# Fourier stage: TensorE's depthwise taps as single products among the returning blocks, and one ACT tap of the second channel block moved to TensorE

## Chip, cores and metric

The program runs on one core of one Trainium2 chip. The metric is the device time of one execution in microseconds (us). The core's engines are TensorE (PE; its weight loads are PEld), VectorE (DVE), ScalarE (ACT), GpSimd (POOL) and SyncE (SP, which issues the loads and stores here). Each engine works through its own list in order and waits on semaphores that the others raise.

## What is computed

Four layers on `x` of shape (2, 64, 256, 256), each `x = x + layer(group_norm(x))`. The third, the Fourier layer, is the one the change touches:

```
x  = einsum('bchw,oc->bohw', x, w_in)            # 64 -> 384 channels
xf = rfft2(8x8 patches of x) * fft_filter
x  = irfft2(xf)                                  # back to 384 x 256 x 256
x  = conv3x3_depthwise(x, w_dw, padding=1)       # 9 taps per channel
x1, x2 = split(x, 2, channels)
x  = gelu(x1) * x2                               # 192 channels
return einsum('bchw,oc->bohw', x, w_out)         # 192 -> 64
```

The other layers are a nine-tap weighting, two Mamba blocks (more than half of the span) and an 8x8 DCT. They stay as they are.

## The kernel before

**Tiles and slots.** `fft_layer` goes through the picture in 32 tile rows (`r`) of 8 lines, in each row first image `b = 0`, then image `b = 1`. One image of one row is a slot `s = 2r + b`, 64 in all. The 384 channels are three blocks (`oc`) of 128 partitions, the 8 lines two halves (`h`) of 4. A half of a block, 128 x 1024 elements, is a unit `u = 3h + oc`, six to a slot. Slots with `b = 0` (even) carry on top the transposes and transforms that prepare the next tile row; odd slots do not.

**The nine taps of a unit** are shared out: the first `N_PE[oc]` run on TensorE as products with a diagonal matrix (`diag`) into one of two PSUM buffers `p_c` (`conv`, L1582), each in two products of 512 columns (i = 0, 1). The next run on ACT as scaled copies into `ta` (L1709). The last five (`ND`) run on DVE (L1810): each adds one tap to `p_c`, the fifth writes `acc` in SBUF. POOL then adds the `ta` to `acc`, one instruction per ACT tap (`sums`, L1910). ACT makes the gelu (L1719, L1720), POOL the gate (L1915, L1919), TensorE the projection (L1590, L1592), DVE the residual and statistics.

**The slot ahead.** While a slot's taps run, TensorE prepares the next slot: for each of 8 pairs `p` a widening (`widen`, L1556, into the only `p_fr`), which DVE filters into one of two `v` (L1816); for each of 16 blocks `j` a product that brings it back (`from_freq`, L1565, into the only `p_i`), which ACT copies to its place in `zb` (`place`, L1688). In even slots four transposes (`turn`, L1535; ACT copies to `ht`) and four transforms (`to_freq`, L1545; ACT copies to `ft`) come in between.

**What sets the order** is a table of 24 ticks for TensorE and ACT: widening p at tick 2p + 1, block j back at tick j + 3 and placed at tick j + 4 on ACT, transposes at ticks 7, 11, 15, 19, transforms at 9, 13, 17, 21, the projections of the slot before at 1 and 4, the products of unit u at tick 4(u - 1) + 1, those of unit 0 of the next slot at tick 21. DVE has a table of 30 taps with filters ahead of taps 3, 5, 8, 10, 13, 15, 18 and 20. `conv` waits until DVE is done with the unit before last (its `p_c` buffer); ACT's copies of a transpose or a transform stand ahead of the next `place`.

Of the kernel before, what the change touches and what calls it, by code (L numbers as in the profile page):

```python
# [1340 lines left out]
def fft_layer(nc, dram, bn2, bn3, H, W):  # L1341
# [4 lines left out]
    NS = 2 * NR  # L1346
# [3 lines left out]
    NJ = T // 128  # L1350
    NP = NJ // 2
    OC = 3
    HR = 4
    UC = HR * W
    WP = W + 2
    TAPS = [(dy, dx) for dy in range(3) for dx in range(3)]
    N_PE = (1, 1, 2)
    ND = 5
    T_PE = [TAPS[:n] for n in N_PE]
    T_ACT = [TAPS[n:9 - ND] for n in N_PE]  # L1360
    T_DVE = TAPS[9 - ND:]
    NA = max(len(t) for t in T_ACT)
    NG = NJ // 4
    with ExitStack() as ctx:
        def sb(name, shape, dt=FP32):
            return ctx.enter_context(nc.sbuf_tensor(name, shape, dt))

        def ps(name, cols):
            return ctx.enter_context(nc.psum_tensor(name, [128, cols], FP32))

        def sem(name):
            return ctx.enter_context(nc.semaphore(name))
# [8 lines left out]
        w_dw = sb("w_dw", [128, OC, 9])  # L1381
        diag = sb("diag", [128, OC, max(N_PE), 128])
        raw = sb("raw", [128, T])
# [4 lines left out]
        zb = [sb(f"zb{b}", [128, OC, P8 + 2, WP]) for b in range(2)]  # L1388
# [8 lines left out]
        p_c = [ps(f"p_c{i}", UC) for i in range(2)]  # L1397
# [14 lines left out]
        zi_done = sem("z_placed")  # L1412
        carried = sem("rows_carried")
        edge = sem("row_below_cleared")
        pc_ps = sem("pe_tap")
        t_done = sem("act_taps")
        tapped = sem("dve_tap")
# [10 lines left out]
        def U(s, u):  # L1428
            return s * 6 + u if s < NS else NS * 6 + (s - NS) * 3 + u
# [20 lines left out]
        def odd(s, u):  # L1450
            return U(s, u) % 2

        def ahead(eng, sem_, value):

            if value > 0:
                eng.wait_ge(sem_, value)

        def rows_of(s):
            return HR if s < NS else 1

        LOW, HIGH = slice(0, 64), slice(64, 128)
        TICKS = 24
        CONV_AT = {4 * (u - 1) + 1: u for u in range(1, 6)}
        NEXT_AT = 21
        PROJECT_AT = (1, 4)
        WIDEN_AT = {2 * p + 1: p for p in range(NP)}
# [56 lines left out]
        def _(pe):  # L1523
# [36 lines left out]
            def from_freq(s, j):  # L1560
                pe.wait_ge(v_done, s * NP + (j // 2 + 1))
                ahead(pe, zi_done, s * NJ + j)
                for oc in range(OC):
                    c = slice(oc * 128, (oc + 1) * 128)
                    last = nc.tensor.matmul(p_i[:, c], v[j // 2 % 2][:, j % 2, c], basis[:, 1, :], start=True, stop=True)  # L1565
                last.then_inc(i_ps, 1)

            def conv(s, b, u):

                h, oc = u // OC, u % OC  # L1570
                if u == 0:
                    if s < NS:
                        pe.wait_ge(zi_done, s * NJ + NJ)
                    else:
                        pe.wait_ge(edge, s - NS + 1)
                ahead(pe, tapped, (U(s, u) - 1) * ND)
                n = 2 if rows_of(s) == HR else 1
                for i in range(n):
                    rows = min(2, rows_of(s))
                    for t, (dy, dx) in enumerate(T_PE[oc]):  # L1580
                        y = h * HR + 2 * i + dy
                        last = nc.tensor.matmul(p_c[odd(s, u)][:, i * 512:i * 512 + rows * W], diag[:, oc, t, :],  # L1582
                                                zb[b][:, oc, y:y + rows, dx:dx + W],
                                                start=(t == 0), stop=(t == len(T_PE[oc]) - 1))
                last.then_inc(pc_ps, 1)

            def product(parts, i, w):
                c = slice(i * 512, i * 512 + w)
# [26 lines left out]
            def slot(r, b, s, first=False, no_next=False, no_row=False):  # L1615
                nb, ns = 1 - b, s + 1
                rows_left = r < NR - 1
                for j in range(TICKS):
                    if j in CONV_AT:
                        conv(s, b, CONV_AT[j])  # L1620
                    if not no_next and j in WIDEN_AT:
                        widen(ns, r + b, nb, WIDEN_AT[j])
                    if not first and j in PROJECT_AT:
                        project(s - 1, nb, r if rows_left else None, PROJECT_AT.index(j))
                    if not no_next:
                        if j in BACK_AT:
                            from_freq(ns, BACK_AT[j])
                        if j == NEXT_AT:
                            conv(ns, nb, 0)
                    if b == 0 and not no_row:  # L1630
                        if j in TURN_AT:
                            turn(r + 1, TURN_AT[j])
                        if j in FREQ_AT:
                            to_freq(r + 1, FREQ_AT[j])
# [4 lines left out]
            for p in range(NP):  # L1639
                widen(0, 0, 0, p)  # L1640
                for j in range(2 * p, 2 * p + 2):
                    from_freq(0, j)
            conv(0, 0, 0)
            slot(0, 0, 0, first=True)
            slot(0, 1, 1)
            for r in range(1, NR - 1):
                for b in range(2):
                    slot(r, b, r * 2 + b)
# [651 lines left out]
```

## Time and profile before

| | |
|---|---|
| median of 3 runs | 19913.28 us (19899.77 to 19913.79) |
| the profiled execution | 19903.3 us |
| its span in the trace | 19901.5 us |
| busy over the span | PE 67%, DVE 92%, ACT 57%, POOL 84% |
| Fourier stage in the span | about 16176 to 19516 us |

The page gives busy shares over the whole span; the stage lies in its slices 33 to 39 of 40. For this change the timelines of single engines inside the stage matter (start of each instruction, length, and in brackets the idle time ahead of it with what ended it), and the busy times of chosen stretches. A matmul of f32 shows in the trace as two instructions, so "x4" in a timeline of PE is two products of the program.

### The profile page before, as it was taken

Reading aid. Unit: us, or ns where it says so; the run is one execution under the profiler, and the core shown is the slowest. Engines: PE = TensorE matmul, PEld = TensorE weight load, DVE = VectorE, ACT = ScalarE, POOL = GpSimd, SP = SyncE. Lnnn points to the kernel's source line nnn. Section 1 sums busy time; section 2 is a strip of 40 time slices with the busy share of each in tenths; the row PEclk is TensorE's granted clock in tenths of the full one; section 3 lists DMA queues with packets and bytes.
Section 4 is the critical chain, followed back from the end, with each engine's and each line's share of the span. In section 5 each row is a group of like instructions: output and inputs, shape, how many; then the busy total and the mean of one; then the engine's idle time right before and its main releaser. Section 6 shows DMA issues by size and latency. Waiting matters only on the chain. (4 is left out here: it accounts for less than half of the span.)

```text
span 19901.5 us, 149974 instructions
## 1 busy us (share of the span) xinstructions
PE 13325.4 (67%) x46814; PEld 4847.9 (24%) x46814; DVE 18394.5 (92%) x11898; ACT 11270.3 (57%) x12399; POOL 16700.9 (84%) x7161
## 2 busy tenths in 40 slices
PE   4776666666666666666666666666666668888885
PEld 2221111111111111111111111111111134444444
DVE  5889999999999999999999999999999979999996
ACT  1115666656665666566666666666656646666663
POOL 3878888888888888888888888888888869999991
PEclk8997777777777777777777777777777779999997
DMA  3325555555555555555455555555555511111113
GB/s 123 103 95 134 133 130 130 134 134 131 128 133 133 135 129 130 134 134 130 130 133 135 129 131 135 133 130 129 134 134 131 127 50 29 29 32 32 32 28 140
DMA packets 616206, 2249.36 MB, mean 113 GB/s; under 512 B 74881, under 2 KB 92147, under 8 KB 591091
## 3 DMA queue, kind: packets, MB, share of 16 engines
q1 hardware_dynamic: 610146, 2232.63, 43.1%
q10 hardware_dynamic: 5265, 7.14, 0.1%
q8 instruction: 376, 6.16, 0.1%
q14 instruction: 419, 3.43, 0.1%
HBM read 990.77 MB, written 174.96 MB: 59 GB/s over the span
## 5 line engine op out<-in xcount | busy, mean ns | idle before, releaser
L1324 POOL TENSOR_TENSOR h<-h,c_bc 128x1024 f32<-128x1024 f32 x4096 | 9619.3, 2359 | 1884.9 <-DVE h L1280 1884.7
L1280 DVE TENSOR_TENSOR_SCAN h<-da,state,px 128x1024 f32<-128x1024 f32 x3328 | 7811.2, 2347 | 273.4 <-PE py L1004 155.5
L1151 ACT ACTIVATE da<-d_bc,a_neg 128x1024 f32<-128x1024 f32 x3328 | 3787.0, 1145 | 3405.8 <-DVE h L1280 3384.6
L990 PE MATMUL px<-cf,bsel 32*128 32x512 f32 x4096 | 2036.5, 1088 | 3864.6 <-DVE h L1280 3864.6
L1274 DVE TENSOR_TENSOR px<-px,du_bc 128x1024 f32<-128x1024 f32 x3328 | 4099.4, 1232 | 332.4 <-PE px L990 87.1
L1910 POOL TENSOR_TENSOR acc<-acc,ta 128x1024 f32<-128x1024 f32 (+1 forms) x1040 | 2426.1, 2341 | 394.8 <-DVE acc L1810 288.6
L1004 PE MATMUL py<-h,ysel 128*32 128x512 f32 x16384 | 2357.4, 700 | 26.0 <-POOL h L1324 24.5
L1810 DVE SCALAR_TENSOR_TENSOR p_c<-zb,w_dw,p_c 128x1024 f32<-128x1024 f32 (+1 forms) x1560 | 1987.0, 1274 | 43.7 <-PE p_c L1582 11.2
L1316 POOL TENSOR_TENSOR xs<-du_bc,b_bc 128x1024 f32<-128x1024 f32 x768 | 1809.5, 2356 | 0.0
L1280 DVE TENSOR_TENSOR_SCAN h<-px,state,xs 128x1024 f32<-128x1024 f32 x768 | 1743.1, 2326 | 0.0
L990 PEld LDWEIGHTS px<-cf,bsel 32*128 32x128 f32 x4096 | 496.1, 291 | 4995.5 <-DVE h L1280 2934.6
L1709 ACT ACTIVATE ta<-zb,w_dw 128x1024 f32<-128x1024 f32 (+1 forms) x1040 | 1170.1, 1130 | 309.3 <-POOL acc L1910 287.6
L1151 ACT ACTIVATE px<-d_bc,a_neg 128x1024 f32<-128x1024 f32 x768 | 857.4, 1116 | 846.6 <-DVE h L1280 844.9
L1565 PE MATMUL p_i<-basis,v 128*128 128x128 f32 x6144 | 947.4, 291 | 433.6 <-ACT zb L1688 402.7
L961 PE MATMUL pm<-hx,w_tap 128*128 128x512 f32 x1024 | 765.9, 917 | 509.2 <-ACT hx L1072 509.2
L1582 PE MATMUL p_c<-zb,diag 128*128 128x512 f32 x2064 | 993.2, 615 | 150.5 <-DVE acc L1810 121.3
L673 POOL TENSOR_TENSOR apr<-apr 128x1024 f32<-128x1024 f32 x390 | 913.5, 2356 | 195.3 <-DVE apr L652 182.0
L1565 PEld LDWEIGHTS p_i<-basis,v 128*128 128x128 f32 x6144 | 776.0, 192 | 847.1 <-issue 552.6
L1004 PEld LDWEIGHTS py<-h,ysel 128*32 128x32 f32 x16384 | 472.9, 121 | 1806.7 <-issue 1348.0
L969 PE MATMUL pm<-hy,w_res 64*128 64x512 f32 x512 | 477.9, 1085 | 602.1 <-ACT u L1082 602.1
L1688 ACT ACTIVATE zb<-p_i 128x384 f32<-128x384 f32 x1024 | 524.2, 512 | 565.7 <-PE p_i L1565 553.8
L652 DVE TENSOR_TENSOR apr<-g,p_f 128x1024 f32<-128x1024 f32 x585 | 689.0, 1215 | 156.3 <-PE p_f L514 146.2
(219 smaller groups left out, 18991.2 us busy)
## 6 DMA issues: line engine op xcount, KB each, us to landing
d_bc<-delta SPq DMA_DIRECT2D x1024, 512.0 KB, 8.5
du_bc<-du SPq DMA_DIRECT2D x1024, 512.0 KB, 8.3
c_bc<-c_rows_dram SPq DMA_DIRECT2D x1024, 512.0 KB, 4.7
b_bc<-c_rows_dram SPq DMA_DIRECT2D x256, 512.0 KB, 8.1
hx<-x_dram SPq DMA_DIRECT2D x252, 256.5 KB, 5.6
st_x<-in_x_dram SPq DMA_DIRECT2D x32, 1024.0 KB, 4.9
ax<-in_x_dram SPq DMA_DIRECT2D x64, 512.0 KB, 3.5
xr<-x_dram SPq DMA_DIRECT2D x64, 512.0 KB, 6.1
```

Source lines behind the costliest of these rows:

```text
L990: last = nc.tensor.matmul(px[(t.par + q + q // 2) % 2][:, cut], bsel[rows, q, :], cf[rows, cut], start=True, stop=True)
L1004: last = nc.tensor.matmul(py[32 * j:32 * j + 32, cut], ysel[:, :], h[:, (4 * q + j) % 8, cut], start=False, stop=(q == Q - 1))
L1151: nc.scalar.activation(out[:, :], d_bc[:, n % J, :], ACT.Exp, scale=a_neg[t.l][:, n:n + 1]).then_inc(da_done, 1)
L1274: nc.vector.tensor_tensor(out=x[:, :], in0=b[:, :], in1=du_bc[:, j, :], op=ALU.mult).then_inc(m1_done, 1)
L1280: nc.vector.tensor_tensor_scan(h[:, n % 8, PAD:T + PAD], a[:, :], x[:, :], state[:, 2 * t.l + t.b, n:n + 1], ALU.mult, ALU.add).then_inc(s ...
L1316: nc.gpsimd.tensor_tensor(out=xs[i][:, :], in0=du_bc[:, n % J, :], in1=b_bc[:, :], op=ALU.mult).then_inc(xs_done, 1)
L1324: nc.gpsimd.tensor_tensor(out=h[:, n % 8, 0:T], in0=h[:, n % 8, PAD:T + PAD], in1=c_bc[q % 2][:, :], op=ALU.mult).then_inc(m2_done, 1)
L1565: last = nc.tensor.matmul(p_i[:, c], v[j // 2 % 2][:, j % 2, c], basis[:, 1, :], start=True, stop=True)
L1582: last = nc.tensor.matmul(p_c[odd(s, u)][:, i * 512:i * 512 + rows * W], diag[:, oc, t, :], zb[b][:, oc, y:y + rows, dx:dx + W], start=(t ...
L1709: nc.scalar.activation(ta[odd(s, u)][t][:, 0:n * W].rearrange("p (y x) -> p y x", y=n), zb[b][:, oc, y:y + n, dx:dx + W], ACT.Identity, sc ...
L1810: nc.vector.scalar_tensor_tensor(out=out, in0=zb[b][:, oc, y:y + n, dx:dx + W], scalar=w_dw[:, oc, m:m + 1], in1=other, op0=ALU.mult, op1= ...
L1910: nc.gpsimd.tensor_tensor(out=acc[h][oc][:, c], in0=acc[h][oc][:, c], in1=ta[o][t][:, c], op=ALU.add).then_inc(added, 1)
```

## The change

`N_PE` becomes (1, 2, 2): the second channel block (units 1 and 4) gets two taps on TensorE and two on ACT (before: one and three). The products of units 1 to 5 are no longer issued as one group at tick 4(u - 1) + 1 but one at a time at ticks 4u - 3, 4u - 2, 4u - 1, and where a unit has four, the fourth also at tick 4u - 1, behind the block that comes back there (`CONV_LATE`). Unit 3 has two. Unit 0 of the next slot stays one group at tick 21, and so do the tail units. The semaphore `pc_ps`, for which DVE waits, rises with a unit's last product.

```
-    N_PE = (1, 1, 2)
+    N_PE = (1, 2, 2)
...
-        CONV_AT = {4 * (u - 1) + 1: u for u in range(1, 6)}
+        PIECES = [2 * n for n in N_PE]
+        CONV_AT = {4 * u + at: (u, k) for u in range(1, 6) for k, at in enumerate((-3, -2, -1)) if k < PIECES[u % OC]}
+        CONV_LATE = {4 * u - 1: (u, 3) for u in range(1, 6) if PIECES[u % OC] == 4}
...
+            def conv_piece(s, b, u, k):
+                h, oc = u // OC, u % OC
+                if k == 0:
...
+                    ahead(pe, tapped, (U(s, u) - 1) * ND)
+                n = len(T_PE[oc])
+                i, t = k // n, k % n
...
+                if k == pieces_of(s, oc) - 1:
+                    last.then_inc(pc_ps, 1)
...
             def conv(s, b, u):
...
+                for k in range(pieces_of(s, u % OC)):
+                    conv_piece(s, b, u, k)
...
                     if j in CONV_AT:
-                        conv(s, b, CONV_AT[j])
+                        conv_piece(s, b, *CONV_AT[j])
...
                         if j in BACK_AT:
                             from_freq(ns, BACK_AT[j])
+                    if j in CONV_LATE:
+                        conv_piece(s, b, *CONV_LATE[j])
+                    if not no_next:
                         if j == NEXT_AT:
                             conv(ns, nb, 0)
```

PE's list at the end of an even slot before, ticks 15 (widening) to 21: `p_fr` is a widening, `p_i` a block that comes back, `p_c` the products, `p_qo<-f_mats` a transpose, `p_qo<-basis` a transform:

```order
L1556 MATMUL p_fr<-w_in,ft 128x384 x2
L1565 MATMUL p_i<-basis,v 128x128 x3
L1535 MATMUL p_qo<-f_mats,hn 128x128 x4
L1565 MATMUL p_i<-basis,v 128x128 x3
L1582 MATMUL p_c<-zb,diag 128x512 x4
L1565 MATMUL p_i<-basis,v 128x128 x3
L1545 MATMUL p_qo<-basis,ht 64x128 x8
L1565 MATMUL p_i<-basis,v 128x128 x3
L1535 MATMUL p_qo<-f_mats,hn 128x128 x4
L1582 MATMUL p_c<-zb,diag 128x512 x2
L1545 MATMUL p_qo<-basis,ht 64x128 x8
```

The four products of unit 5 stand in one group ahead of the last two blocks. The same ticks after the change:

```order
L1559 MATMUL p_fr<-w_in,ft 128x384 x2
L1568 MATMUL p_i<-basis,v 128x128 x3
L1585 MATMUL p_c<-zb,diag 128x512
L1538 MATMUL p_qo<-f_mats,hn 128x128 x4
L1568 MATMUL p_i<-basis,v 128x128 x3
L1585 MATMUL p_c<-zb,diag 128x512
L1568 MATMUL p_i<-basis,v 128x128 x3
L1548 MATMUL p_qo<-basis,ht 64x128 x8
L1585 MATMUL p_c<-zb,diag 128x512
L1568 MATMUL p_i<-basis,v 128x128 x3
L1585 MATMUL p_c<-zb,diag 128x512 x2
L1538 MATMUL p_qo<-f_mats,hn 128x128 x4
```

Unit 4's fourth product now stands behind a block, ahead of the transpose; unit 5's first product is ahead of the second last block, its second behind the transform, and its last two behind the last block.

On POOL, a slot's adds (`acc`, units 4, 5 and 0, then 1, 2 and 3) and gates (`ge`) before:

```order
L1910 TENSOR_TENSOR acc<-acc,ta 128x1024 x8
L1915 TENSOR_TENSOR ge<-ge,acc 128x1024
L1919 TENSOR_TENSOR ge<-ge,acc 64x1024
L1910 TENSOR_TENSOR acc<-acc,ta 128x1024 x8
L1915 TENSOR_TENSOR ge<-ge,acc 128x1024
L1919 TENSOR_TENSOR ge<-ge,acc 64x1024
```

and after:

```order
L1923 TENSOR_TENSOR acc<-acc,ta 128x1024 x7
L1928 TENSOR_TENSOR ge<-ge,acc 128x1024
L1932 TENSOR_TENSOR ge<-ge,acc 64x1024
L1923 TENSOR_TENSOR acc<-acc,ta 128x1024 x7
L1928 TENSOR_TENSOR ge<-ge,acc 128x1024
L1932 TENSOR_TENSOR ge<-ge,acc 64x1024
```

One add less in each group; nothing else moved on POOL. DVE's list is the same.

## Rows read from the trace of the kernel before

**Rows 1.** Costliest groups of the stage: busy us, mean ns; idle before

```profile
L1910 POOL TENSOR_TENSOR acc<-acc,ta 128x1024 f32<-128x1024 f32 x1024 | 2414.5, 2367 | 370.1 <-DVE acc L1810 265.4 <-POOL acc L1910 3.5 <-ACT ta L1709 0.9
```

**Rows 2.** Busy time by stretch: thirty rows, an odd slot, behind two releases

```profile
core 0: us, PE busy (x) PEld busy (x) DVE busy (x) ACT busy (x) POOL busy (x), PEclk, DMA share, GB/s
16280.09:19352.87 3072.78, 2549.87 (x12960) 1385.86 (x12961) 2830.32 (x2522) 2005.44 (x2490) 2825.91 (x1201) 0.99 0.12 31
18124.00:18128.00 4.00, 4.00 (x14) 1.34 (x16) 3.93 (x4) 2.92 (x2) 3.71 (x3) 1.00 0.01 2
18226.00:18231.00 5.00, 5.00 (x8) 1.53 (x8) 3.57 (x3) 4.33 (x4) 4.71 (x3) 0.50 0.01 2
18075.90:18123.84 47.94, 39.26 (x182) 20.53 (x178) 46.96 (x44) 31.14 (x38) 45.82 (x20) 1.00 0.00 1
```

**Rows 3.** Timeline of PE at releases: start, length (us), instructions [idle before, released by]

```profile
16280.09 3.78 PE L1582 MATMUL p_c<-zb,diag 128*128 128x512 f32 x4 [3.35 <-DVE acc L1810]
...
18021.80 2.50 PE L1582 MATMUL p_c<-zb,diag 128*128 128x512 f32 x4 [3.35 <-DVE acc L1810]
...
18123.98 1.99 PE L1582 MATMUL p_c<-zb,diag 128*128 128x512 f32 x4 [3.35 <-DVE acc L1810]
...
18225.85 3.78 PE L1582 MATMUL p_c<-zb,diag 128*128 128x512 f32 x4 [3.36 <-DVE acc L1810]
18229.56 1.65 PE L1556 MATMUL p_fr<-w_in,ft 64*128 64x384 f32 x4
...
19352.87 1.99 PE L1582 MATMUL p_c<-zb,diag 128*128 128x512 f32 x4 [3.35 <-DVE acc L1810]
```

**Rows 4.** Timeline of PE in an even slot

```profile
18029.88 1.08 PE L1590 MATMUL p_qo<-ge,w_out 128*64 128x512 f32 x4
...
18031.89 0.94 PE L1565 MATMUL p_i<-basis,v 128*128 128x128 f32 x6
...
18041.12 0.60 PE L1535 MATMUL p_qo<-f_mats,hn 128*128 128x128 f32 x4
18042.91 0.91 PE L1565 MATMUL p_i<-basis,v 128*128 128x128 f32 x6 [1.18 <-ACT zb L1688]
18043.65 1.88 PE L1582 MATMUL p_c<-zb,diag 128*128 128x512 f32 x4
18045.46 0.92 PE L1556 MATMUL p_fr<-w_in,ft 64*128 64x384 f32 x4
18046.31 0.94 PE L1565 MATMUL p_i<-basis,v 128*128 128x128 f32 x6
18047.17 1.09 PE L1545 MATMUL p_qo<-basis,ht 128*64 128x128 f32 x16
18049.46 0.91 PE L1565 MATMUL p_i<-basis,v 128*128 128x128 f32 x6 [1.19 <-ACT zb L1688]
18050.29 0.92 PE L1556 MATMUL p_fr<-w_in,ft 64*128 64x384 f32 x4
...
18065.22 3.60 PE L1582 MATMUL p_c<-zb,diag 128*128 128x512 f32 x8
```

**Rows 5.** Timeline of DVE, the same even slot, the odd slot behind it

```profile
18062.05 0.96 DVE L1816 TENSOR_TENSOR v<-p_fr,filt 128x768 f32<-128x768 f32 x1 [1.36 <-PE p_fr L1556]
...
18069.41 5.26 DVE L1810 SCALAR_TENSOR_TENSOR p_c<-zb,w_dw,p_c 128x1024 f32<-128x1024 f32 x4
...
18075.90 3.94 DVE L1810 SCALAR_TENSOR_TENSOR p_c<-zb,w_dw,p_c 128x1024 f32<-128x1024 f32 x3
...
18123.84 3.94 DVE L1810 SCALAR_TENSOR_TENSOR p_c<-zb,w_dw,p_c 128x1024 f32<-128x1024 f32 x3
```

**Rows 6.** Timeline of POOL in that even slot, and of DVE at the stage's end

```profile
18060.76 7.38 POOL L1910 TENSOR_TENSOR acc<-acc,ta 128x1024 f32<-128x1024 f32 x3 [3.69 <-DVE acc L1810]
...
19452.94 0.69 DVE L1832 TENSOR_TENSOR fxo<-p_qo,fxr 128x512 f32<-128x512 f32 x1 [9.15 <-PE p_qo L1592]
```

More of the change, by code:

```diff
@@ L1566, in from_freq, with pieces_of @@
                 last.then_inc(i_ps, 1)
-            def conv(s, b, u):
[L1570 to L1585, printed above, removed]
+            def conv_piece(s, b, u, k):
+                h, oc = u // OC, u % OC
+                if k == 0:
+                    if u == 0:
+                        if s < NS:
+                            pe.wait_ge(zi_done, s * NJ + NJ)
+                        else:
+                            pe.wait_ge(edge, s - NS + 1)
+                    ahead(pe, tapped, (U(s, u) - 1) * ND)
+                n = len(T_PE[oc])
+                i, t = k // n, k % n
+                rows = min(2, rows_of(s))
+                dy, dx = T_PE[oc][t]
+                y = h * HR + 2 * i + dy
+                last = nc.tensor.matmul(p_c[odd(s, u)][:, i * 512:i * 512 + rows * W], diag[:, oc, t, :],
+                                        zb[b][:, oc, y:y + rows, dx:dx + W], start=(t == 0), stop=(t == n - 1))
+                if k == pieces_of(s, oc) - 1:
+                    last.then_inc(pc_ps, 1)
+            def pieces_of(s, oc):
+                return len(T_PE[oc]) * (2 if rows_of(s) == HR else 1)
+            def conv(s, b, u):
+                for k in range(pieces_of(s, u % OC)):
+                    conv_piece(s, b, u, k)
             def product(parts, i, w):
```

## The prediction

> **What bounds the kernel now.** The change touches only the Fourier stage, 16176 to 19516 us of the span, so I read that stage alone, in this order.
>
> First, who is full. Over thirty tile rows DVE and POOL are each busy 92% (2830 and 2826 of 3073 us) and TensorE 83% [rows 2]. No engine is the plain bound; two of them lean on each other, and in such a case the share of busy time decides nothing. So I read the period. TensorE waits for DVE once per tile row, always for about 3.35 us, before the first product of unit 1 in the even slot (31 times; I call this the release). From the first of these releases to the thirtieth after it a row takes (19352.87 - 16280.09) / 30 = 102.43 us [rows 3]. A row is one odd slot (no transposes) and one even slot (with the transposes and transforms of the next row).
>
> Second, which slot has slack. On DVE an odd slot begins at 18075.90 and the next even one at 18123.84: 47.94 us [rows 5]. DVE is busy for 46.96 of them [rows 2], so an odd slot is DVE from end to end. That leaves 102.43 - 47.94 = 54.49 us for the mean even slot, 6.6 us more for the same DVE work. In it DVE stands before its filters, waiting for PE's p_fr (1.36 us in the row shown) [rows 5], while PE waits for ACT copies (1.18 and 1.19 us before blocks that come back) [rows 4]. PE and ACT pass single buffers to and fro; POOL in turn waits 3.69 us for DVE there [rows 6]. So the even slot is a chain on PE and ACT, not the adds on POOL.
>
> Third, the clock. The product pair after a release takes 1.99, 2.50 or 3.78 us [rows 3]; 10 of the 31 are the long kind, 5 the middle one, 16 the short. In the stretch behind a long one the granted clock is 0.50 (1.2 GHz), behind a short one 1.00 (2.4 GHz) [rows 2]; before each of them PE had been idle 3.35 us.
>
> **What the change removes.** Two of 16 ACT taps per slot and with them two of 16 adds on POOL, 2 x 2.367 us [rows 1]. On POOL 20 instructions a slot become 18, 47.3 us become 42.6. I cost this at nothing in the odd slot, since DVE fills it, and at nothing in the even one, since POOL already waits there. The exception is the end of the stage, where DVE stands 9.15 us until POOL and ACT have finished [rows 6]: the last slot and the one before end about three adds sooner, 3 x 2.37 = 7 us gained, once.
>
> **What it adds.** Four products a slot. A pair of products starts 1.81 us before the block after it [rows 4], so one is 0.905 us. Where each lies decides.
>
> **What it moves.** Units 1, 2, 4 and 5 now have four products, unit 3 has two. They stand one at a time at ticks 4u-3, 4u-2 and 4u-1, and the fourth behind the block that comes back at 4u-1. Before, unit 5 stood as four products ahead of the last two blocks, done at 18068.8, just before DVE wanted it at 18069.41 [rows 4, 5]. Now its last two products stand behind the last block (tick 19). DVE cannot begin unit 5 before them, so I add up PE's own chain from the release to that product. Nothing in it waits for DVE: each filter that a block needs is done one or more blocks earlier. Start-to-start times at full clock [rows 4]:
> - the release reaches PE 0.14 us after DVE's unit 0 begins (18123.84 to 18123.98) [rows 3, 5];
> - 8 widenings x 0.85 (18045.46 to 18046.31) = 6.80;
> - 2 projections x 2.01 (18029.88 to 18031.89) = 4.02;
> - 16 blocks that come back: 11 ahead of a product x 0.74 (18042.91 to 18043.65), 3 ahead of a transform x 0.86, 2 ahead of a widening or a transpose x 0.83 (18049.46 to 18050.29) = 12.38;
> - 3 transposes with their copies x 1.79 (18041.12 to 18042.91) = 5.37;
> - 3 transforms with their copies x 2.29 (18047.17 to 18049.46) = 6.87;
> - 18 products, of which the three behind a transform (units 3, 4, 5, second product) lie in its wait of 1.19 us and cost nothing; if that cover went, 0.9 each. 15 x 0.905 = 13.58.
>
> Sum 49.16, and under 0.1 until the last product has ended: 49.2 us. DVE has its unit 4 by 40.1 and ends it at 46.6 (a unit is 6.49 us, 18069.41 to 18075.90 [rows 5]), so it now waits 2.6 us for unit 5, and the slot ends at 49.2 + 6.49 = 55.7 us at full clock. Behind that wait stand unit 5 itself, POOL's adds for it, and PE's next release. (The late fourth products of units 1, 2 and 4 keep DVE waiting up to 0.9 us each as well; it makes that up, since it is not the chain there.) The blocks came back a little earlier than before; it is the place of unit 5 that costs. ACT's first-gate pair may hold block 2 back by up to 0.5 us; I leave it out and put it in the upper end.
>
> Now the clock on that chain. A long release loses (3.78 - 1.99) + (1.65 - 0.92) = 2.5 us against a short one [rows 3, 4], of which today's slot, where DVE runs beside it, feels part. In the new even slot PE is the chain, so all of it lands on the end. With today's share it is (10 x 2.5 + 5 x 1.6) / 31 = 1.1 us a row (1.6 is my estimate for the middle kind: 0.5 on the pair [rows 3], 0.7 on the slow widening behind it, and part of a projection), with every release long 2.5. The idle time before it grows: PE's last pair of the odd slot waits for DVE's unit 4 (47.94 - 6.49 = 41.45) and is out 2 us later, so it idles 4.5 us instead of 3.35. I take 1.8, the middle, and keep both ends. Even slot: 49.2 + 1.8 + 6.49 = 57.5, against 54.49: **+3.0 us**.
>
> The odd slot: the same sum without transforms puts unit 2's last product at 18.9 us, where DVE wants it at 18.4, while unit 2's four products no longer stand ahead of filter 2's widening; I take +0.2, a bound from the wait of 0.5 and the slack regained. New is that PE idles ahead of it too: it has finished the even slot's list at about 49.2 + 0.8 + 1.8 + 1.0 = 52.8 and is released at 55.7, 2.9 us. No row shows a slow release after a shorter idle time than 3.35, so this costs 0 to 2.5; I take 0.7, a quarter of the releases. Odd slot: **+0.9 us**.
>
> **Sum.** 31 x (3.0 + 0.9) = 121, less 7 at the end: +114 us. The profiled execution took 19903.3 us (span 19901.5), 10 us under the median of the three runs; on the median the forecast is 19913 + 114 = **20027 us**.
>
> The Trainium skill ("TensorE: Matmul & The Clock Gate", Part 1) says that the penalty of the slow ramp stays below 1% of a typical kernel span and need not be fitted. For the whole of this kernel the rows agree (31 x 1.1 = 34 us of 19902), but for this change it is most of the sum: without any slow release I would get the second rival below.
>
> **Rivals.**
> - *POOL was the bound* (faster). If the adds on POOL set the pace of the even slot, through ACT's taps that wait for free buffers, two adds less free it and both slots fall to DVE's 47.94: a row gains 102.43 - 95.9 = 6.5 us, 31 rows 203, so about 19705. For it: POOL is busy as long as DVE, 47.3 us of work a slot. Against it: in the even slot POOL itself waits for DVE, and PE's list alone is longer than 47.94 there. It decides only if unit 5's last product is out before 41.4 us; between there and about 48 the gain is partial, 19800 or so.
> - *The chain grows, the clock is kept* (no difference). If no release is slow any more, the even slot is 55.7 (+1.2) and the odd one +0.2: 31 x 1.4 - 7 = +36, 19950. For it: TensorE has four more products a slot, and a slow clock appears only behind idle time. Against it: the idle time gets longer, not shorter.
> - *Every release is slow* (slower still). Even slot 49.2 + 0.5 + 2.5 + 6.49 = 58.7 (+4.2), odd +2.7: 31 x 6.9 - 7 = +207, 20120.
> - *Nothing is freed or late* (no difference): DVE's wait for unit 5 is paid back because the next slot then starts with its blocks ready; the price is then under 1 us a row, 19913 to 19940.
>
> **How the numbers follow.** Forecast, with a share of slow releases between today's and all of them: 0.63. Every release slow: 0.15. The two without a difference: 0.08 and 0.06. POOL was the bound, whole or in part: 0.08. A measurement of this kernel can tell about 0.2% (40 us) from no change. Slower by more is 0.63 + 0.15 = 0.78, within it 0.14, faster 0.08. The range leaves out the faster rival and the lower part of the no-difference ones, some 0.14, and a little at the top: 19935 (full clock, no odd-slot price) to 20125.
>
> **What would show it.** Right: in the even slot DVE waits some 2 to 4 us for p_c ahead of unit 5, 31 times; PE waits for DVE ahead of unit 1 at the start of the odd slot too, not of the even one alone; the even slot is 56 to 58 us on DVE, the odd one 48 to 50; DVE's waits for p_fr shrink; POOL's busy time falls by about 300 us (128 x 2.37) without the span following. Wrong: no wait ahead of unit 5; the last product of unit 5 before 47 us of the slot; or an odd slot far from 48 us with a full clock, which would mean that DVE's order, not PE's list, was misread.

## The result, and the profile after the change

The changed kernel takes 20213.6 us (median of 4 runs, 20212.1 to 20220.1); the kernel before took 19910.4 beside it. The ratio is 1.0154, 95% interval 1.0138 to 1.0169: 303 us slower. The sign was forecast; the size was +114 and the range ended at 20125, so the sum was wrong. The profiled execution has a span of 20210.1 us against 19901.5: 308.6 us to be found.

**The period.** PE's release, which stood once in a row in [rows 3], now stands twice, and nearly always at the low clock. Timeline of PE after the change, at both releases of a row and the next one (start, length, instructions, idle before and its releaser):

```profile
16289.59 2.08 PE L1585 MATMUL p_c<-zb,diag 128*128 128x512 f32 x2 [4.96 <-DVE acc L1823]
...
18038.82 2.07 PE L1585 MATMUL p_c<-zb,diag 128*128 128x512 f32 x2 [3.50 <-DVE acc L1823]
...
18045.23 1.98 PE L1585 MATMUL p_c<-zb,diag 128*128 128x512 f32 x4
...
18090.83 2.08 PE L1585 MATMUL p_c<-zb,diag 128*128 128x512 f32 x2 [4.96 <-DVE acc L1823]
...
18096.84 1.99 PE L1585 MATMUL p_c<-zb,diag 128*128 128x512 f32 x4
...
18151.46 2.07 PE L1585 MATMUL p_c<-zb,diag 128*128 128x512 f32 x2 [3.50 <-DVE acc L1823]
...
19667.79 2.08 PE L1585 MATMUL p_c<-zb,diag 128*128 128x512 f32 x2 [4.96 <-DVE acc L1823]
```

From 16289.59 to 19667.79 lie thirty rows of 112.61 us, against 102.43: 30 x 10.18 = 305 us. The first even release comes 9.5 us later than before (16280.09 in [rows 3]), the 31st 314.9 later, the end 308.6 later: behind the last row 6.3 us are gained, where the prediction had 7 from the three adds less on POOL. So what failed is the sum per row. The odd slot here, 18038.82 to 18090.83, is 52.0 us (before 47.94), the even one, to 18151.46, 60.6 (before 54.49).

**DVE in the even slot.** In [rows 5] its unit 5 began with no wait. Timeline of DVE after the change:

```profile
18090.69 3.93 DVE L1823 SCALAR_TENSOR_TENSOR p_c<-zb,w_dw,p_c 128x1024 f32<-128x1024 f32 x3
...
18132.17 0.96 DVE L1829 TENSOR_TENSOR v<-p_fr,filt 128x768 f32<-128x768 f32 x1 [2.22 <-PE p_fr L1559]
18133.88 5.27 DVE L1823 SCALAR_TENSOR_TENSOR p_c<-zb,w_dw,p_c 128x1024 f32<-128x1024 f32 x4 [0.76 <-PE p_c L1585]
18144.82 5.26 DVE L1823 SCALAR_TENSOR_TENSOR p_c<-zb,w_dw,p_c 128x1024 f32<-128x1024 f32 x4 [4.36 <-PE p_c L1585]
18151.32 3.94 DVE L1823 SCALAR_TENSOR_TENSOR p_c<-zb,w_dw,p_c 128x1024 f32<-128x1024 f32 x3
```

The wait stands where the prediction put it, ahead of unit 5. But unit 5 begins 18144.82 - 18090.69 = 54.13 us into the slot, where the forecast had 49.2 and a clock term of 1.8. The wait of 0.76 ahead of unit 4 is one of the late fourth products.

**PE and ACT at the end of that slot.** Timeline of PE, then of ACT, after the change:

```profile
18135.46 0.91 PE L1568 MATMUL p_i<-basis,v 128*128 128x128 f32 x6 [1.18 <-ACT zb L1701]
18136.21 1.02 PE L1585 MATMUL p_c<-zb,diag 128*128 128x512 f32 x2
18139.03 0.91 PE L1568 MATMUL p_i<-basis,v 128*128 128x128 f32 x6 [1.80 <-ACT zb L1701]
18139.87 1.09 PE L1548 MATMUL p_qo<-basis,ht 128*64 128x128 f32 x16
18140.90 1.13 PE L1585 MATMUL p_c<-zb,diag 128*128 128x512 f32 x2
```

```profile
18136.23 1.05 ACT L1732 ACTIVATE ge<-acc 128x1024 f32<-128x1024 f32 x1
18137.30 1.05 ACT L1733 ACTIVATE ge<-acc 64x1024 f32<-64x1024 f32 x1
18138.38 0.51 ACT L1701 ACTIVATE zb<-p_i 128x384 f32<-128x384 f32 x1
```

On ACT the pair of the first gelu (tick 17) stands ahead of the copy of the block that PE has just finished. PE cannot bring the next one back into the only `p_i` before that copy: from the product at 18136.21 to the next block go 2.82 us, where the same step takes 0.86 when the copy is prompt (18055.45 to 18056.31 in the odd slot). So 1.96 us are new. The kernel before had the same gelu at the same place on ACT (its timeline):

```profile
18065.25 1.05 ACT L1719 ACTIVATE ge<-acc 128x1024 f32<-128x1024 f32 x1
18066.32 1.06 ACT L1720 ACTIVATE ge<-acc 64x1024 f32<-64x1024 f32 x1
18067.40 0.51 ACT L1688 ACTIVATE zb<-p_i 128x384 f32<-128x384 f32 x1
```

and PE did unit 5's four products in just that time, 18065.22 for 3.60 us [rows 4]. They cost nothing there; taking them away freed nothing, and put them where they cost.

**The clock behind a release.** Busy time by stretch, behind the odd and the even release after the change (PEclk is the granted clock; 0.50 is 1.2 GHz):

```profile
18038.90:18042.40 3.50, 3.50 (x6) 0.93 (x6) 3.43 (x3) 3.50 (x3) 3.36 (x2) 0.50 0.00 0
18090.90:18094.40 3.50, 3.50 (x6) 0.94 (x6) 3.43 (x3) 3.50 (x3) 3.50 (x2) 0.50 0.01 2
```

All 31 even releases (4.96 us idle ahead) and 30 of the 31 odd ones (3.50) look like this; at one odd release (16349.78) the clock falls only behind the first product. Before, 15 of 31 met the low clock.

**POOL.** Groups of POOL and of DVE after the change, by form. Against [rows 1] POOL has 128 adds less and is 299 us less busy, and it waits for DVE 857 us instead of 265. Apart from the stage's end nothing followed from it.

```profile
L1923 POOL TENSOR_TENSOR acc<-acc,ta 128x1024 f32<-128x1024 f32 x896 | 2115.1, 2362 | 944.9 <-DVE acc L1823 856.9 <-POOL acc L1923 6.9
L1823 DVE SCALAR_TENSOR_TENSOR p_c<-zb,w_dw,p_c 128x1024 f32<-128x1024 f32 x1536 | 1977.0, 1287 | 320.3 <-PE p_c L1585 288.7
```

DVE's group stood waiting for PE's `p_c` 289 us in all.

### The profile page after: what moved, and what is told of

Read it like the earlier page. It is cut to its first block and busy times, and to the rows that moved or that the text cites. A ratio compares the mean times of both kernels' runs of the same rounds, so it can differ in the third digit from the quotient of the medians.

```text
span 20210.1 us, 150617 instructions
## 1 busy us (share of the span) xinstructions
PE 13648.2 (68%) x47330; PEld 4881.7 (24%) x47330; DVE 18428.9 (91%) x11899; ACT 11127.4 (55%) x12269; POOL 16395.8 (81%) x7031
## 5 line engine op out<-in xcount | busy, mean ns | idle before, releaser
L1923 POOL TENSOR_TENSOR acc<-acc,ta 128x1024 f32<-128x1024 f32 (+1 forms) x910 | 2125.2, 2337 | 971.4 <-DVE acc L1823 881.9
L1585 PE MATMUL p_c<-zb,diag 128*128 128x512 f32 x2580 | 1366.8, 628 | 280.4 <-DVE acc L1823 275.6
L1722 ACT ACTIVATE ta<-zb,w_dw 128x1024 f32<-128x1024 f32 (+1 forms) x910 | 1011.5, 1126 | 225.5 <-POOL acc L1923 203.7
```

The lines of the kernel that those rows point to most:

```text
L1722: nc.scalar.activation(ta[odd(s, u)][t][:, 0:n * W].rearrange("p (y x) -> p y x", y=n), zb[b][:, oc, y:y + n, dx:dx + W], ACT.Identity, sc ...
L1923: nc.gpsimd.tensor_tensor(out=acc[h][oc][:, c], in0=acc[h][oc][:, c], in1=ta[o][t][:, c], op=ALU.add).then_inc(added, 1)
```

## The experiments

P is the reading that PE's chain between its releases sets both slots, with unit 5's place, the gelu and the clock as its terms. Times are medians; ratios are to the kernel before, run beside.

**Taking the change apart.** Order alone (the new table with `N_PE = (1, 1, 2)`), shares alone (the old table with `N_PE = (1, 2, 2)`), and the change with unit 5 back as one group:

```
e3_unit5_group, against the changed kernel
-                    if j in CONV_AT:
+                    if j == 17:
+                        conv(s, b, 5)
+                    elif j in CONV_AT and j < 17:
                         conv_piece(s, b, *CONV_AT[j])
-                    if j in CONV_LATE:
+                    if j in CONV_LATE and j < 17:
```

> The order of the change alone: one product at a time as in the changed kernel, but the shares of before (one, one, two taps on TensorE; 16 ACT taps and POOL adds per slot). Theory P (the place of unit 5's last two products, behind the last block that comes back, sets the end of the even slot): that place is unchanged, only four products less stand ahead of it (4 x 0.9 = 3.6 us): the even slot about 57 us, the odd about 50, a row 107, in all 19910 + 31 x 4.6 = about 20050. Rival L (the load: the four products more are what costs, the order is harmless or helps): no slower than before, 19850 to 19920. Rival C (it is all the slow clock at the releases): every release slow, PE's idle time ahead of them over 3.4 us, some 19910 + 31 x 4 = 20030, but with no wait of DVE ahead of unit 5.

Measured 20061.7, 1.0079 (1.0064 to 1.0094), near the 20050 that P gave. Both releases of a row idle 3.49 and 4.96 us as in the full change, and DVE waits 4.35 us for unit 5 in most even slots. Order alone costs half of the whole.

> The shares of the change alone (one, two, two taps on TensorE, 14 ACT taps and POOL adds per slot), with the products of a unit in one group at its old tick. Theory P: four products more lie on PE's chain in the even slot (3.6 us), but unit 5 stands ahead of the last two blocks; DVE gets it about 3 us later than before: even slot 57 to 58 us, odd slot 49 to 50, in all 19910 + 31 x 4 = about 20030. Rival L (load): most of the change's loss of 300 us is here, 20150 to 20210. Rival POOL (adds were the bound): faster than before, 19700 to 19850.

Measured 20115.8, 1.0106 (1.0089 to 1.0123): 86 us more than expected. A row is 109.14 us, 6.7 more than before. Four more products a slot at 0.905 are 7.2 us a row, but not all of the 6.7 is products: all but one of its 30 even slots are 57.7 or 57.8 us with 9.0 us from PE's release to the first returning block, and the one with 7.34 us there, at full clock, is 56.08. So 1.7 us of the even slot are the low clock, where the mean row of the kernel before has about 0.5 of it (e8_before_warm below), and about 5.5 us are products. DVE never waits for `p_c` there, but for `p_fr`, in every slot:

```profile
17532.03 0.96 DVE L1816 TENSOR_TENSOR v<-p_fr,filt 128x768 f32<-128x768 f32 x1 [2.87 <-PE p_fr L1556]
...
17584.86 0.96 DVE L1816 TENSOR_TENSOR v<-p_fr,filt 128x768 f32<-128x768 f32 x1 [1.68 <-PE p_fr L1556]
```

The two halves, +158 and +212 us, are more than the whole: scattered, some of the new products do lie in gaps.

> The changed kernel with one thing undone: unit 5's four products stand in one group at tick 17 again, ahead of the last two blocks; units 1 to 4 stay single. Theory P: DVE gets unit 5 some 5 us earlier in the even slot (4.36 us of waiting go) and the 1.80 us in which PE waited for ACT's gelu before a block is covered again; PE then is the later of the two at the next release and does not idle ahead of the odd slot, which so keeps its clock: even slot 56 to 57, odd 49 to 50, a row 106, about 20210 - 31 x 6.5 = 20010. Rival L: the place of these two products is worth little, 20150 to 20210. Rival C (the clock alone): as long as every release is slow, no change, 20190 to 20220.

Measured 20007.9, 1.0052 (1.0037 to 1.0067), as expected: 206 of the 303 us hang on the place of unit 5's products, with what comes along with it (the gelu is covered again, and the odd release is fast). The row is 105.81 us, DVE has no wait at unit 5, PE no idle time ahead of the odd release. The even one still has 4.42 us and is slow (timeline of PE in that run):

```profile
17557.19 2.07 PE L1585 MATMUL p_c<-zb,diag 128*128 128x512 f32 x2 [4.42 <-DVE acc L1825]
```

**The two missed terms by themselves.** `GELU_AT` from 17 to 20; then, with the gelu back at 17, products that nobody reads at the end of each slot (they fill PE's idle time ahead of the release); then both:

```
e5_after_warm, against the changed kernel, at the end of a slot
+                if not no_next:
+                    for _ in range(14 if b else 10):
+                        nc.tensor.matmul(p_i[:, 384:512], ident, basis[:, 1, :], start=True, stop=True)
```

> The changed kernel with one thing moved: ACT's gelu of the first half stands at tick 20 instead of 17, so behind the copies of the last blocks and not ahead of the copy of block 13. If the uncovered gelu is a term of the loss, PE's wait of 1.80 us ahead of block 14 shrinks to nothing in both slots, the even slot ends 1.9 us sooner, the odd one 0.8 us: 20210 - 31 x 2.7 = about 20130. If it is not (the wait only changes its place), no change within 0.1%, 20190 to 20215.

Measured 20113.0, 1.0105 (1.0090 to 1.0120): 101 us less than the changed kernel, 17 better than expected. The even slot is 58.96 us, the odd one 50.27, and DVE's wait for unit 5 falls to 2.39 (timeline of DVE in that run):

```profile
17544.04 5.26 DVE L1823 SCALAR_TENSOR_TENSOR p_c<-zb,w_dw,p_c 128x1024 f32<-128x1024 f32 x4 [2.39 <-PE p_c L1585]
```

In the odd slot PE now idles 3.04 us, and the release behind it is at the low clock for a shorter time (its first product takes 1.41 us, where it took 2.07), so part of what the odd slot gains is clock.

> The changed kernel with products that nobody reads (10 at the end of each even slot, 14 at the end of each odd one, into columns of the PSUM tile of the returning blocks that no one uses), to keep TensorE at work in the 3.50 and 4.96 us in which it idles ahead of a release. If the slow clock is a term of the loss, the releases are fast again (a product pair of 1.99 instead of twice 1.0 to 2.0 us), the even slot ends 2.3 us sooner, the odd one 2 to 2.5: 20210 - 31 x 4.6 = about 20070. If the clock does not matter for the end (theory P alone), no change, 20190 to 20215; if the added products stand in the way, slower than 20215.

Measured 20111.5, 1.0104 (1.0087 to 1.0121): 102 us less, not 143. All odd releases and 28 of the 31 even ones start at full clock (1.13 us for the first product instead of 2.07), but the gelu's gap remains, and behind it PE falls to the low clock in 23 of the 30 even slots seen. Timeline of PE in that run:

```profile
17646.86 0.91 PE L1568 MATMUL p_i<-basis,v 128*128 128x128 f32 x6 [1.81 <-ACT zb L1704]
17647.70 1.81 PE L1548 MATMUL p_qo<-basis,ht 128*64 128x128 f32 x16
17649.44 2.05 PE L1585 MATMUL p_c<-zb,diag 128*128 128x512 f32 x2
```

The transform takes 1.81 us, where it took 1.09 at 18139.87 above; from 17647.70 to 17651.40 the granted clock is 0.54. So the even slot gains only 0.8 us (59.80), the odd one 2.5 (49.53).

> The changed kernel with both repairs at once: the first gelu of a slot behind tick 20 in place of 17, and unread products at the end of each slot (8 in even, 13 in odd) so that the release finds TensorE at its full clock. Alone each took about 100 us off (20113.0 and 20111.5, from 20213.6). Theory P (the two terms that the forecast left out are the uncovered gelu, about 1.95 us of an even slot, and the clock of the release, about 2.25 us of each slot; they lie at different places of PE's chain and add up): an even slot of 55.7 to 56.5 us, an odd one of 48.2 to 49.2, a row of 104 to 105.5, and so 19950 to 20000 us. Rival Q (they overlap: the gap that the gelu leaves is also what makes the clock fall again within the slot, or the late gelu's own wait at the slot's end takes the place): not below 20050, with the slow first half of the chain still to be seen behind the gap.

Measured 20000.2, 1.0046 (1.0032 to 1.0060), at the edge of what P gave and below what Q allowed: 213 us less than the changed kernel, where the two alone sum to 203. They add in a row, but not in each slot, where the overlap that Q named is real. The even slot gains 1.66 and 0.82 us by one of them alone and 4.05 by both: with the gelu's gap gone the clock falls in mid-slot in none of them. The odd slot gains 1.75 and 2.49 alone and 2.97 by both, since part of the later gelu's gain was clock. That the total agrees within 10 us is in part luck. Timelines of DVE, then of PE, in that run:

```profile
17506.79 3.93 DVE L1826 SCALAR_TENSOR_TENSOR p_c<-zb,w_dw,p_c 128x1024 f32<-128x1024 f32 x3
...
17526.68 3.94 DVE L1826 SCALAR_TENSOR_TENSOR p_c<-zb,w_dw,p_c 128x1024 f32<-128x1024 f32 x3 [0.76 <-PE p_c L1585]
...
17555.84 3.93 DVE L1826 SCALAR_TENSOR_TENSOR p_c<-zb,w_dw,p_c 128x1024 f32<-128x1024 f32 x3
...
17606.00 5.26 DVE L1826 SCALAR_TENSOR_TENSOR p_c<-zb,w_dw,p_c 128x1024 f32<-128x1024 f32 x4 [2.39 <-PE p_c L1585]
...
17612.50 3.94 DVE L1826 SCALAR_TENSOR_TENSOR p_c<-zb,w_dw,p_c 128x1024 f32<-128x1024 f32 x3
```

```profile
17555.98 1.13 PE L1585 MATMUL p_c<-zb,diag 128*128 128x512 f32 x2 [1.54 <-DVE acc L1826]
...
17559.90 1.98 PE L1585 MATMUL p_c<-zb,diag 128*128 128x512 f32 x4
```

Odd slot 49.05 us, even slot 56.66, unit 5 at 50.16; the other even slots seen are 56.57, with unit 5 at 50.07. The forecast's own chain at full clock had 55.7 and 49.2. From the release to the end of the first projection go 3.92 us (17555.98 to 17559.90), where the changed kernel takes 6.01 in the even slot (18090.83 to 18096.84) and 6.41 in the odd one: the slow clock is 2.1 and 2.5 us a slot. The odd slot's wait of 0.76 (17526.68) stands ahead of unit 2, for its late fourth product; before, DVE had no wait there.

> The changed kernel with unit 5's four products put back as one group at tick 17 (as in the run that gave 20007.9) and 12 unread products at the end of the odd slot, so that the release of the even slot, the only one with idle time ahead of it there (4.42 us), runs at the full clock. Theory P (the rest of that run's loss, 98 us against the kernel before, is mainly the slow clock of 31 even releases at 2.0 to 2.25 us each, and what the late fourth products of units 2 and 4 cost DVE is the remainder): 60 to 75 us less, 19930 to 19950, a row of 103.5 to 104 us against 102.43. Rival Q (the late pieces and the fuller TensorE list set the even slot by themselves; the clock lies beside them): within 25 us of 20008, with the waits of DVE for unit 2 and 4 larger than 0.76 us.

Unit 5 in its group and the even release at full clock: measured 19927.8, 1.0010 (1.0000 to 1.0020), 2 us below the lower end of what P gave. So the loss splits into 206 us for unit 5's place (with the gelu that it uncovers and the second slow release, which is gone when the group is back), 80 for the even release's clock, and 19 for the rest, which the medians can hardly tell from nothing. The trace shows what this rest is: the odd slot is 48.80 us against 47.94, and DVE waits 0.76 us in it ahead of unit 2. That is 27 us in 31 rows, less the 6 gained at the stage's end. The mean even slot is 54.5 as before.

**Did the products that stand bare set the even slot before, too?** The kernel before with its own shares; only where products stand is changed.

> The kernel before with the same 10 unread products at the end of each odd slot: what the slow clock costs there. By its rows, 15 of 31 releases are slow and a row with a slow one takes 0.3 or 1.4 us more: 31 x 0.55 = 17 us, so about 19890, hardly to be told from no change; all releases fast, each row 101.9. If the slow clock cost all of its 1.1 us per row: 19870.

Measured 19891.6, 0.9994 (0.9984 to 1.0003): as P had it, and not told from no change. That is not because a slow release costs nothing in the kernel before. An even slot behind a short release is 53.93 us (from 18123.84 in [rows 5] to 18177.77), one behind a long release 55.46. Timeline of DVE in the kernel before:

```profile
17303.70 3.94 DVE L1810 SCALAR_TENSOR_TENSOR p_c<-zb,w_dw,p_c 128x1024 f32<-128x1024 f32 x3
...
17359.16 3.94 DVE L1810 SCALAR_TENSOR_TENSOR p_c<-zb,w_dw,p_c 128x1024 f32<-128x1024 f32 x3
...
18177.77 3.94 DVE L1810 SCALAR_TENSOR_TENSOR p_c<-zb,w_dw,p_c 128x1024 f32<-128x1024 f32 x3
```

PE goes from a short release to the first returning block in 5.62 us. The middle releases lose 1.6 us there and the slot grows by 0.3; the long ones lose 2.6 to 2.8, and it grows by 1.3 to 1.5. So this order swallows the first 1.3 us, and the rest lands: ten long and five middle releases make some 16 us in all. The sum is small because half of the releases are fast.

```
e6_gaps, against the kernel before (conv_piece as in the change)
+        CONV_AT = {1: [(1, 0), (1, 1)], 5: [(2, 0), (2, 1), (2, 2), (2, 3)], 8: [(3, 0)], 10: [(3, 1)], 12: [(4, 0)], 14: [(4, 1)],
+                   16: [(5, 0)], 17: [(5, 1), (5, 2)], 18: [(5, 3)]}
-        CARRY_AT, GELU_BACK_AT, GELU_AT = 1, 5, 17
+        CARRY_AT, GELU_BACK_AT, GELU_AT = 1, 5, 20
```

> The kernel before (its shares, units 1 and 2 in groups at their old ticks) with the products of units 3, 4 and 5 where PE waits for ACT: one behind each transpose and each transform (ticks 8, 10, 12, 14, 16, 18), only two of unit 5 ahead of the second last block; ACT's gelu at tick 20. If the place of a product decides (theory P), six of the eight exposed products of these units cost nothing, 5 us of the even slot: PE's chain 49, DVE's end about 50 instead of 54.5, 19905 - 31 x 4 = about 19780. If POOL's 16 adds per slot bind by then (48.9 us a slot with their gaps), a part of that comes, 19820 to 19870. If single products cost of themselves, no faster than before.

Measured 20117.4, 1.0107 (1.0092 to 1.0122), a miss of 340 us. With sixteen adds a slot a later gelu is in POOL's way: its gate waits for ACT, its adds come late, and ACT's taps wait for a free `ta`. No run has the later gelu alone with sixteen adds; that it is the gelu, and not the new order, is read from these waits. Groups of ACT and of POOL in that run:

```profile
L1717 ACT ACTIVATE ta<-zb,w_dw 128x1024 f32<-128x1024 f32 (+1 forms) x1040 | 1173.5, 1130 | 560.5 <-POOL acc L1918 538.0 <-DVE zb L1895 21.5
L1923 POOL TENSOR_TENSOR ge<-ge,acc 128x1024 f32<-128x1024 f32 (+1 forms) x130 | 304.2, 2340 | 254.4 <-ACT ge L1728 254.4
```

> The same with 10 products that nobody reads at the end of each odd slot, against the slow clock in the even one. If the clock is a term there too, 20 to 60 us less than without them (about 19740); if DVE or POOL is the bound, the same time.

The same with 10 unread products at the end of the odd slot: 20117.1, 1.0107 (1.0092 to 1.0122). This run says nothing of the clock, since it did not change it. PE's idle time ahead of the even release fell from 4.45 to 2.21 us, but the product pair behind it still takes 2.87 us or more in every row (2.86 without). Timeline of PE in that run:

```profile
17487.68 2.87 PE L1583 MATMUL p_c<-zb,diag 128*128 128x512 f32 x4 [2.21 <-DVE acc L1821]
```

Then the even slot alone, unit 5 still as singles at ticks 16 to 18, and the even slot's gelu at tick 14:

> The kernel before with one change in the even slot alone: the products of units 3, 4 and 5 behind a transpose or a transform (ticks 8, 10, 12, 14, 16, 18; two of unit 5 at tick 17), and ACT's first gelu at tick 14, where ACT waits about 3 us for a transform. Odd slots as before. If the place of the products on PE's chain decides (theory P), the even slot falls from 54.5 to 50 to 52.5 us, a row from 102.4 to 98 to 100.4: 19905 - 31 x 2 to 4.4 = 19770 to 19840. If POOL's 16 adds a slot (48.9 us with their gaps) bind, no lower than 97.8 us a row. If the late gelu was not what spoilt the earlier attempt (20117), it is slow again, over 20000.

Measured 19963.3, 1.0032 (1.0021 to 1.0044), a miss again. An earlier gelu waits 1.09 us for POOL, and the copies behind it, for which PE waits 2.17, wait with it:

```profile
17677.19 1.06 ACT L1729 ACTIVATE ge<-acc 128x1024 f32<-128x1024 f32 x1 [1.09 <-POOL acc L1920]
```

> The same with 10 products that nobody reads at the end of each odd slot. If the slow clock at the release is still a term, 20 to 60 us less than without; if not, the same.

The same with 10 unread products: 20011.4, 1.0054 (1.0041 to 1.0066), dearer, not cheaper. All even releases are at full clock now, but POOL has its adds done at the same place of the slot, 35.2 us in, so the gelu only waits longer for it, and PE 3.73 us for the copy behind it. Timeline of ACT in that run:

```profile
17588.64 1.06 ACT L1732 ACTIVATE ge<-acc 128x1024 f32<-128x1024 f32 x1 [2.65 <-POOL acc L1923]
```

Behind that gap the granted clock falls in mid-slot, in each of the 30 even slots, where it did so in 14 in the run before; those 14 slots were 55.8 to 57.2 us, the others 54.6. And the odd release, with the same 2.02 us of idle time ahead, is slow in 30 rows of 31, where it was in 14. The products moved the low clock from the even release to two other places.

> The shares of the change (14 ACT taps and POOL adds a slot, 20 products) in that good order: unit 1's four products at ticks 1 and 2, unit 4's at 12 to 15 in the even slot, 13 and 14 in the odd one. It tells whether fewer adds on POOL are worth anything once PE's chain is short. If PE's list is the bound (theory P), the four products more cost 2 to 4 us a row against the same order with the old shares, 31 x 2 to 4 = 60 to 120 us more. If POOL was the bound there, less time than with the old shares.

Measured 20045.0, 1.0070 (1.0057 to 1.0083): 82 us over the run without the new shares. Two adds less on POOL did not pay for four products more.

The last pair leaves gelu and unit 5 where they were, and moves only units 3 and 4 of the even slot, four products, each behind a transpose or a transform:

```
e13_gaps_u34, against the kernel before (conv_piece as in the change)
+        CONV_EVEN = {1: [(1, 0), (1, 1)], 5: [(2, 0), (2, 1), (2, 2), (2, 3)], 8: [(3, 0)], 10: [(3, 1)], 12: [(4, 0)], 14: [(4, 1)],
+                     17: [(5, k) for k in range(4)]}
```

> The kernel before, changed in its even slot only: the products of units 3 and 4 stand singly behind transforms at ticks 8, 10, 12 and 14; the group of unit 5 stays as four at tick 17 and the gelu where it was. Theory P (in the order of before too, PE's products that stand bare between blocks set the even slot's length, and those of unit 5 cost nothing only because the gelu stands there): an even slot of 51 to 52.5 us against 54.49, the odd one as before, so 2 to 3.6 us of each of the 33 rows, 19795 to 19850 us. Rival Q (POOL, which still has 16 adds, or the gelu that waits for POOL's gate, binds as soon as PE is shorter): an even slot of 53.5 us or more with a wait of PE for ACT's copy in it, no faster than 19890.

Measured 19804.0 (19796.4 to 19807.8), 0.9947 (0.9934 to 0.9961): faster than both kernels, as P had it. Busy time of its odd and of its even slot, then PE's timeline in the even one:

```profile
17519.22:17567.38 48.16, 39.29 (x182) 20.53 (x178) 46.95 (x43) 31.10 (x38) 46.18 (x20) 1.00 0.00 1
17567.38:17618.24 50.86, 46.56 (x254) 25.63 (x256) 47.19 (x43) 35.68 (x45) 48.01 (x21) 0.97 0.25 63
```

```profile
17586.90 0.60 PE L1537 MATMUL p_qo<-f_mats,hn 128*128 128x128 f32 x4
17587.34 1.02 PE L1584 MATMUL p_c<-zb,diag 128*128 128x512 f32 x2
17588.68 0.91 PE L1567 MATMUL p_i<-basis,v 128*128 128x128 f32 x6 [0.32 <-ACT zb L1697]
...
17591.23 1.09 PE L1547 MATMUL p_qo<-basis,ht 128*64 128x128 f32 x16
17592.25 1.13 PE L1584 MATMUL p_c<-zb,diag 128*128 128x512 f32 x2
17593.52 0.91 PE L1567 MATMUL p_i<-basis,v 128*128 128x128 f32 x6
```

From a transpose to the next block go 1.78 us (17586.90 to 17588.68) with a product between them, and 1.79 without [rows 4]; from a transform 2.29 either way. Four products at 0.905 are 3.6 us of the even slot, and it lost 54.49 - 50.86 = 3.6; with every release at full clock in both orders (e8_before_warm and the run below) it is 53.98 - 50.53 = 3.45. POOL, busy 48.0 of 50.9 us, is close to being the next bound.

> The run before with 10 unread products at the end of the odd slot. Theory P: if the shorter slot leaves PE idle ahead of the even release and that release runs at the low clock, 10 to 40 us less than the run before; if the release there is fast anyhow, the same within 10. Rival Q (POOL or ACT binds): no less than the run before.

With 10 unread products: 19796.0 (19792.2 to 19799.3), 0.9943 (0.9931 to 0.9955). All its even releases are at full clock (the product pair in 1.98 or 1.99 us, in the run before 2.6 to 3.8), and yet only 8 us less, which these runs hardly tell apart; 10 to 40 were expected. The slack of 1.3 us is there in this order too: in the run before all even releases but one lost 1.5 to 1.7 us up to the first block, and the slot was 0.2 to 0.4 us longer than 50.53; the one that lost 2.7 had 51.90.

## Why the prediction was wrong in size

- **What bounds it** (a chain on PE and ACT in the even slot, DVE in the odd one, POOL not): right. Two adds less a slot were worth the 7 us at the stage's end that were forecast (measured 6.3) and nothing else, and moving four products off the chain gave some 3.5 us. That POOL's side can be left out holds for the changed kernel, with the gelu late too (e4_gelu_late); it does not hold with sixteen adds a slot, where POOL's gate and ACT's taps bind as soon as the gelu moves (e6_gaps, e9_gaps_even).
- **Products behind a transform cost nothing, elsewhere 0.905 each**: right for the four that were moved (2.29 from transform to block either way; e13_gaps_u34), and about three quarters of the price where they stand in groups (5.5 of 7.2 us a row in e2_alloc_only).
- **The place of unit 5**: right in mechanism. The wait ahead of it was forecast as 2 to 4 us and is 4.36, and putting the group back gave 206 of 303 us, with the gelu's gap and the odd release's clock in them.
- **The step that failed** is the sum of PE's chain, "49.2", in the item of the sixteen blocks, and with it the sentence that the blocks come back a little earlier and only unit 5's place costs. It priced every block at a pitch from a row where ACT's copy was prompt. The block behind the gelu is not: 2.82 us from product to block, 1.96 more than its price. What the removed group had covered was not looked for. The measured chain is the 50.07 us of e12_gelu_late_warm, 1.96 for the gelu and 2.1 for the clock, together 54.13 as seen. The 0.9 us between 49.2 and 50.07 have in them 0.34 of a wait ahead of block 2, the place for which 0.5 was left to the upper end, and 0.4 of single products: 0.905 was read ahead of a widening (not of a block, as the prediction says), and one product took 0.86 ahead of a block and 0.95 ahead of a widening or a projection (17571.08 less 17570.22 and 17564.38 less 17563.43 in that run).
- **The clock**: the direction was right, the share wrong. In the even slot I took 1.8, between today's share and all of them; it was 2.1, every time. In the odd slot I took 0.7, with a quarter of the releases; it was 2.5, in all but one of them. The reason given, that no row shows a slow release after a shorter idle time, did not bear: the chain above is longer than I summed, so PE idled 3.50 there and not 2.9, and in e4_gelu_late the releases behind 3.04 us are slow too. That today's slot feels part of a long release is right: 1.3 to 1.5 us of 2.6 to 2.8 (e8_before_warm).
- **The odd slot** was to grow by 0.9 and grew by 4.1. DVE's waits in it (0.76, 0.18, 0.76, 0.62, 0.76 and 0.76, in the timeline of DVE from 18038.68) add up to 3.8. Full clock takes 2.5 of the 4.1 away (e5_after_warm: 49.53), the later gelu on top of it 0.5 (e12_gelu_late_warm: 49.05). The last 1.1 stands ahead of unit 2: DVE begins it 19.89 us into the slot (17526.68 in that run), where it began at 18.73 before (18094.63). This is the place for which the prediction had 18.9 against 18.4 and took +0.2, so a second term of the sum was too small: unit 2's late fourth product (0.76), and the wait for `p_fr` ahead of it (0.66; before, 0.35 in all). The prediction's list of the odd slot named neither the gelu nor a gap at tick 17, though ACT's order there is the same.
- **The rival with every release slow** (20120) was nearest, and has the right clock; it lacks the same gelu, 31 rows x 2 slots x some 1.7 us (what e4_gelu_late took off a slot, clock included: 60.62 - 58.96, 52.02 - 50.27), 105 us.
- **The Trainium skill**, "TensorE: Matmul & The Clock Gate", Part 1, says that the ramp's penalty stays below 1% of a typical kernel span. It does here: the 102 us of 20214 that e5_after_warm took off are 0.5%. But that is a third of what the change cost, and 8 to 13 us in the orders that swallow the first 1.3 us of a slow release (e8_before_warm, e14_gaps_u34_warm): the share of the span does not say what the clock is worth to a change.

Still open: why the order before has 1.3 us of slack behind a release and the changed one, or its shares alone, none; and what decides the clock behind idle times of the same length.

## What to carry to other kernels

Before a group of instructions is split or moved, look at what the engines beside it do during the group: if a long step of another engine holds a single buffer there, the group is its cover, costs nothing where it stands, and costs twice when it goes, once for the gap it leaves and once for the place it takes. Put single pieces into gaps that the trace shows, each with its own row (behind a transpose or a transform here), not at even distances. And when the other engine starts to wait for the chain, price idle time ahead of a release at the low clock in full, for every release (2.1 to 2.5 us here); where that engine runs beside it, read from a slow and a fast row how much of the loss lands (here all but 1.3 us), and how many releases are slow. When idle time is filled to keep the clock, look whether the clock changed at all (in e7_gaps_warm it did not), and where it falls instead (e10_gaps_even_warm).

## What the runs showed of the hardware

- The low clock followed idle times much shorter than the 3.35 us of [rows 3]. In e9_gaps_even and e11_gaps_new_shares product pairs behind 2.02 us of idle time took 2.5 to 3.6 us, in other rows of the same run 1.98 or 1.99; in e5_after_warm the clock fell behind a gap of 1.81, in e7_gaps_warm the pair was as slow behind 2.21 us as behind 4.45 in e6_gaps. Timeline of PE in e9_gaps_even (the granted clock is 0.57 in the first of these pairs, 1.00 in the second):

```profile
17487.27 3.34 PE L1585 MATMUL p_c<-zb,diag 128*128 128x512 f32 x4 [2.02 <-DVE acc L1820]
...
17799.23 1.99 PE L1585 MATMUL p_c<-zb,diag 128*128 128x512 f32 x4 [2.02 <-DVE acc L1820]
```

  The idle time ahead of it alone does not say which level a stretch gets.
- POOL's adds and DVE's taps kept their lengths through the change: an add took 2.37 us before and 2.36 after, a tap 1.286 and 1.287 us.
